# Gated cross-attention and MLP: second 256 tokens as seven block products on 128-token blocks

### What is the reference?

```python
# x: (2, 1024, 256), ctx: (2, 77, 256); layernorm without weights
def xattn(query, key, key_mask):                # dim 256
    q = query @ Wq.T + bq
    k, v = split(key @ Wk.T + bk)
    attn = softmax(where(key_mask, -inf, q @ k.T))
    return (attn @ v) @ Wfc.T + bfc
def ffn(x):                                     # k0, k1, k2 are booleans, read as +1 / -1
    h = s0 * concat([x, -x]) @ sign(k0)         # 512 -> 1024
    h = relu(h) * 2
    h = s1 * (h @ sign(k1))                     # 1024 -> 1024
    h = relu(h) * 2
    return s2 * (h @ sign(k2))                  # 1024 -> 256
x = x + tanh(g_xattn) * xattn(layernorm(x), ctx, mask)
x = x + tanh(g_ffn) * ffn(layernorm(x))
```

### Which lines change?

The second 256 tokens of the first chunk no longer go through `mlp` but through `transformed_chunk` with c = 0, as blocks of 128 tokens: two blocks of tokens, two halves of the features, seven block products of 4 x 8 matmuls with 128 columns. A group there is one PSUM bank of four tiles by 128 tokens, where c > 0 has two groups of two tiles by 256. S1 and S2 are made by VectorE during the first 256 tokens, S3 and S4 by GpSimd, S4 after the low half of T1. The Newton correction of the output scale goes from VectorE to GpSimd in all chunks. The order of small operations on VectorE and ScalarE for c = 0 is a new one.

```diff
+        def groups(c):
+            return range(1 if c == 0 else Q)
+        def step_of(c):
+            return Q if c == 0 else 1
+        def width_of(c):
+            return HALF // 2 if c == 0 else HALF
+        def tiles_in(c, q):
+            return slice(0, KH // 2) if c == 0 else slice(2 * q, 2 * q + 2)
+        def group(c, q):
+            return slice(None), tiles_in(c, q), slice(0, width_of(c))
...
         @block.gpsimd
+            def correct_out_scale(c, halves):
+                s, unit = span(halves), unit_count(c, halves)
+                pool.wait_ge(norms.guess_done, unit)
+                pool.wait_ge(norms.aggregated, unit)
+                nc.gpsimd.tensor_scalar(correction[:, 0, s], norms.mean_var[:, s, 1], 1.0, EPS, ALU.mult, ALU.add)
+                n = then(nc.gpsimd.tensor_tensor(correction[:, 1, s], norms.guess[:, s], norms.guess[:, s], ALU.mult))
+                pool.wait_ge(pool_step, n)
+                n = then(nc.gpsimd.tensor_tensor(correction[:, 2, s], correction[:, 0, s], correction[:, 1, s],
+                                                 ALU.mult))
+                pool.wait_ge(pool_step, n)
+                n = then(nc.gpsimd.tensor_scalar(correction[:, 3, s], correction[:, 2, s], -0.5, 1.5,
+                                                 ALU.mult, ALU.add))
+                pool.wait_ge(pool_step, n)
+                pool.wait_ge(out_gate_done, 1)
+                nc.gpsimd.tensor_scalar(out_scale[:, c, s], correction[:, 3, s], out_gate[:, 2:3], 1.0,
+                                        ALU.mult, ALU.mult).then_inc(out_scale_done, 1)
...
-            sums = [("S1", second[:, 0:KH // 2], second[:, KH // 2:], ALU.add),
-                    ("S2", S["S1"], first[:, 0:KH // 2], ALU.subtract),
-                    ("S3", first[:, 0:KH // 2], second[:, 0:KH // 2], ALU.subtract),
-                    ("S4", first[:, KH // 2:], S["S2"], ALU.subtract)]
...
+            for part in both:
+                correct_out_scale(0, [part])
+            pool.wait_ge(S_done["S2"], KH // 2)
+            for k in range(KH // 2):
+                nc.gpsimd.tensor_tensor(S["S3"][:, k], first[:, k], second[:, k],
+                                        ALU.subtract).then_inc(S_done["S3"], 1)
+
+            for c in range(NC):
                 hi, lo = operand["B11"]
-                for q in range(Q):
+                for q in groups(c):
                     pool.wait_ge(operand_hi["B11"], pair_count(c, q))
...
                 for name in ("T2", "T3", "T4", "T1"):
...
+                if c == 0:
+                    for k in range(KH // 2):
+                        nc.gpsimd.tensor_tensor(S["S4"][:, k], first[:, KH // 2 + k], S["S2"][:, k],
+                                                ALU.subtract).then_inc(S_done["S4"], 1)
                 for name in ("C11", "C21", "C22", "C12"):
...
+                    if name == "C11" and c + 1 < NC:
+                        correct_out_scale(c + 1, both)
         @block.vector
...
                     if halves and n == (11 if part is None else 12):
-                        residual(next_c, halves, value_scale(next_c, halves))
-                    if part == 0 and n == 8:
-                        correct_out_scale(0, [0])
-                    if halves and n == (12 if part == 0 else 13):
+                        scale_step = value_scale(next_c, halves)
+                        dve.wait_ge(W1_done, 2 * KH - len(ACT_PIECES))
+                        V.tensor_tensor(S["S1"][:], W1[:, 1, 0:KH // 2], W1[:, 1, KH // 2:],
+                                        ALU.add).then_inc(S_done["S1"], KH // 2)
+                        residual(next_c, halves, scale_step)
+                    if n == 12:
                         normalise(next_c, halves)
-                        correct_out_scale(next_c, halves)
-                if halves:
-                    split_lo(next_c, halves)
+                dve.wait_ge(S_done["S1"], KH // 2)
+                V.tensor_tensor(S["S2"][:], S["S1"][:], W1[:, 0, 0:KH // 2],
+                                ALU.subtract).then_inc(S_done["S2"], KH // 2)
+                split_lo(next_c, halves)
+                dve.wait_ge(x_in[1], 16)
+                variance(queries, 1, both)
...
             mlp(0, 0, 0, [1])
-            mlp(0, 1, 1, both)
-            for c in range(1, NC):
+            for c in range(NC):
                 transformed_chunk(c, c + 1 if c + 1 < NC else None)
         @block.tensor
...
+                def block_product(name, weights, features):
+                    for u in groups(c):
+                        pe.wait_ge(bank_free[name], pair_count(c, u))
+                        for m, tile in enumerate(range(KH // 2)[tiles_in(c, u)]):
+                            for i, ready in enumerate((operand_hi, operand_lo)):
+                                for k in range(KH // 2):
+                                    if m == 0 and k % 2 == 0:
+                                        pe.wait_ge(ready[features], pair_count(c, 0 if c == 0 else k // 2))
+                                    last = nc.tensor.matmul(product_ps(c, name, u)[:, m],
+                                                            weights[:, k, tile * P:(tile + 1) * P],
+                                                            operand[features][i][:, k, 0:width_of(c)],
+                                                            start=(k == 0 and i == 0),
+                                                            stop=(k == KH // 2 - 1 and i == 1))
+                        last.then_inc(product_mm, step_of(c))
...
+                if c == 0:
+                    transpose_probs(n, both)
                 pe.wait_ge(S_done["S2"], KH // 2)
...
+                block_product("P6", S["S2"], "T2")
+                if c == 0:
+                    attend_values(n, both)
...
+                block_product("P7", S["S3"], "T3")
...
+                block_product("P4", A22, "T4")
+                block_product("P5", S["S1"], "T1")
                 pe.wait_ge(S_done["S4"], KH // 2)
...
+                block_product("P3", S["S4"], "B22")
```

More of the change, by code:

```diff
@@ L407, in _ @@
                 for name in ("T2", "T3", "T4", "T1"):
                     hi, lo = operand[name]
-                    for q in range(Q):
+                    for q in groups(c):
                         pool.wait_ge(operand_hi[name], pair_count(c, q))
-                        nc.gpsimd.tensor_tensor(lo[:, pair(q)], diff[name][:, pair(q)], hi[:, pair(q)],
-                                                ALU.subtract).then_inc(operand_lo[name], 1)
+                        nc.gpsimd.tensor_tensor(lo[group(c, q)], diff[name][group(c, q)], hi[group(c, q)],
+                                                ALU.subtract).then_inc(operand_lo[name], step_of(c))
@@ L471, in mlp @@
                         root(norms, next_c, halves)
-                if halves:
-                    split_hi(next_c, halves)
+                split_hi(next_c, halves)
+                root(queries, 1, both)
             def transformed_chunk(c, n):
@@ L479, in relu_block, with keep_block, block_hi @@
                     act.wait_ge(block_mm, block_count(c, name, q))
-                    return nc.scalar.activation(dst[:, pair(q)], block_ps(name, q), ACT.Relu)
+                    return nc.scalar.activation(dst[group(c, q)], block_ps(c, name, q), ACT.Relu)
+                def keep_block(dst, name, q):
+                    relu_block(dst, name, q).then_inc(relu_done, step_of(c))
+                def block_hi(name):
+                    for q in groups(c):
+                        relu_block(operand[name][0], name, q).then_inc(operand_hi[name], step_of(c))
@@ L482, in difference_hi @@
                 def difference_hi(name):
-                    for q in range(Q):
+                    for q in groups(c):
                         act.wait_ge(diff_done[name], pair_count(c, q))
-                        nc.scalar.activation(operand[name][0][:, pair(q)], diff[name][:, pair(q)],
-                                             ACT.Copy).then_inc(operand_hi[name], 1)
+                        nc.scalar.activation(operand[name][0][group(c, q)], diff[name][group(c, q)],
+                                             ACT.Copy).then_inc(operand_hi[name], step_of(c))
@@ L489, in keep_first_product @@
                 def keep_first_product(u):
                     act.wait_ge(product_mm, product_count(c, "P1", u))
-                    nc.scalar.activation(p1[:, pair(u)], product_ps("P1", u), ACT.Copy).then_inc(p1_done, 1)
+                    nc.scalar.activation(p1[group(c, u)], product_ps(c, "P1", u),
+                                         ACT.Copy).then_inc(p1_done, step_of(c))
                 def split_total(name):
-                    for u in range(Q):
+                    for u in groups(c):
+                        kept = total[name][group(c, u)]
@@ L512, in transformed_chunk @@
[L512 to L518, removed]
```

(164 more changed lines are left out.)

126 lines of the change are left out of this document (51 added, 75 removed).

### Where does the old version spend its time?

How to read it: one execution, slowest core, us unless ns; L and a number is a source line. 1 busy time by engine, 2 the same in 40 slices (tenths; PEclk the granted TensorE clock), 3 DMA queues, 4 the chain that set the end, 5 groups by cost and what they waited for, 6 DMA issues and landing times.

```text
span 194.2 us, 4156 instructions
## 1 busy us (share of the span) xinstructions
PE 189.0 (97%) x1631; PEld 165.6 (85%) x1631; DVE 132.6 (68%) x327; ACT 97.4 (50%) x224; POOL 101.4 (52%) x114
## 2 busy tenths in 40 slices
PE   7999999999998999999999999999999999999994
PEld 3978888988986888998898889998898888888883
DVE  1686999768587679946985479937984177443531
ACT  4564641443605289750565289750564379604620
POOL 3577993366653447950364047950354048942640
PEclk9999999999999999999999999999999999999999
DMA  5999400000000020000000110000000110000002
GB/s 185 348 414 413 168 2 3 0 0 5 0 0 3 20 88 5 0 3 0 0 0 3 45 67 0 0 5 2 0 3 0 68 43 0 0 3 0 3 28 80
DMA packets 3907, 9.75 MB, mean 50 GB/s; under 512 B 432, under 2 KB 1328, under 8 KB 3888
## 3 DMA queue, kind: packets, MB, share of 16 engines
q1 hardware_dynamic: 3312, 8.44, 11.5%
q10 hardware_dynamic: 576, 1.05, 1.5%
HBM read 7.39 MB, written 2.10 MB: 49 GB/s over the span
## 4 chain that ended last, share of the span: by engine, by line
PE 93%; DVE 3%; ACT 1%; issue 1%; DVEq 0%
PE hid L1049 38%; PE hid L971 12%; PE aux L1102 11%; PE hid L1037 11%; PE aux L1016 4%; PE aux L894 3%; PE hid L936 3%; PE aux L917 3%; PE aux L1142 2%; PE aux L929 2%; PE hid L1120 1%; PE hid L1110 1%; DVE x_sb L676 1%; PE aux L1110 1%; DVE xn L689 1%; PE aux L909 1%
## 5 line engine op out<-in xcount | busy, mean ns | idle before, releaser
L417 POOL TENSOR_TENSOR h_lo<-diff_T,h_hi 128x512 f16<-128x512 f32 x18 | 20.8, 1164 | 32.3 <-ACT diff_T L500 32.3
L411 POOL TENSOR_TENSOR T_lo<-diff_T,T_hi 128x512 f16<-128x512 f32 x24 | 26.9, 1159 | 9.6 <-ACT T_hi L486 9.6
L1049 PE MATMUL hid<-T_hi,S 128*128 128x256 f16 x144 | 21.6, 273 | 0.0
L1049 PE MATMUL hid<-T_lo,S 128*128 128x256 f16 x144 | 21.6, 273 | 0.0
L498 ACT ACTIVATE h_hi<-diff_T 128x512 f16<-128x512 f32 x18 | 11.3, 628 | 15.4 <-DVE diff_T L783 15.3
L1037 PE MATMUL hid<-nT_hi,W 128*128 128x256 f16 x96 | 18.3, 273 | 0.0
L1037 PE MATMUL hid<-nT_lo,W 128*128 128x256 f16 x96 | 18.3, 273 | 0.0
L971 PE MATMUL hid<-h_hi,W 128*128 128x256 f16 x128 | 16.6, 273 | 0.0
L971 PE MATMUL hid<-h_lo,W 128*128 128x256 f16 x128 | 16.6, 273 | 0.0
L405 POOL TENSOR_TENSOR h_lo<-r,h_hi 128x512 f16<-128x512 f32 x6 | 7.0, 1159 | 18.1 <-ACT h_hi L506 18.1
L1049 PEld LDWEIGHTS hid<-T_lo,S 128*128 128x128 f16 x144 | 14.1, 98 | 1.6
(11 more groups left out here) (169 smaller groups left out, 452.3 us busy)
## 6 DMA issues: line engine op xcount, KB each, us to landing
k_sb<-k SPq DMA_DIRECT2D x3, 512.0 KB, 8.8
xT_sb<-xT SPq DMA_DIRECT2D x3, 512.0 KB, 13.1
x_sb<-x SPq DMA_DIRECT2D x3, 512.0 KB, 12.3
out<-x_sb SPq DMA_DIRECT2D x3, 512.0 KB, 2.6
xT_sb<-xT SPq DMA_DIRECT2D x2, 256.0 KB, 7.4
out<-x_sb SPq DMA_DIRECT2D x4, 128.0 KB, 1.9
wfc_bfc_sb<-wfc_bfc ACTq DMA_DIRECT2D x1, 384.0 KB, 7.4
wkT_sb<-wkT ACTq DMA_DIRECT2D x1, 256.0 KB, 3.6
```

Source lines behind the costliest of these rows:

```text
L411: nc.gpsimd.tensor_tensor(lo[:, pair(q)], diff[name][:, pair(q)], hi[:, pair(q)], ALU.subtract).then_inc(operand_lo[name], 1)
L417: nc.gpsimd.tensor_tensor(h2[1][at], total[name][:, pair(u)], h2[0][at], ALU.subtract).then_inc(out_lo[name], 1)
L1049: last = nc.tensor.matmul(product_ps(name, u)[:, m], weights[:, k, column:column + P], operand[features][i][:, k], start=(k == 0 and i == ...
```

### How long did it take before?

| what | value |
|---|---|
| time, median of three | 196.1 us (196.07 to 196.62) |
| the profiled execution's own time | 196.06 us |
| its span | 194.2 us |
| TensorE matmul (PE) busy | 189.0 us, 97% |
| TensorE weight load (PEld) busy | 165.6 us, 85% |
| VectorE (DVE) busy | 132.6 us, 68% |
| GpSimd (POOL) busy | 101.4 us, 52% |
| ScalarE (ACT) busy | 97.4 us, 50% |
| PE share of the chain that ended last | 93% |

### What was expected?

TensorE was taken to bound the kernel, working almost without a gap. A 1.7 us matmul gain against work added on VectorE and GpSimd put the next chunk at 68 instead of 66.0; sum 196.1 + 1.6 = 197.7 us, range 194.8 to 201.0.

### Faster or slower?

Run time stayed within half a per cent, up by 0.44%.

The changed kernel takes 197.33 us (197.0 to 197.42) against 196.5 us for the kernel before in the same rounds: a ratio of 1.0044, with a 95% interval of 1.0032 to 1.0056. It is slower by about 0.87 us.

A forecast was written before the change was run, and what follows sets the result against it.

The forecast's parts named there:

- The matmuls: TensorE, second layer: 128 matmuls of 256 columns (14.0 us) become 224 of 128 at 0.055 us (12.3 us), gaining 1.7 us.
- S1 ahead of the residual: VectorE's sum S1 stands before the residual and normalisation that the transposes at 36.7 us need: 1 to 2 us of delay.
- GpSimd's chain as what sets the end: GpSimd's low halves, S4 and corrections, 15.0 us without a gap from T2 at about 49 us, end the stage.
- the wait that was foreseen: On GpSimd after T2, in the stage of the second 256 tokens: T3 waits behind softmax work; no size given.
- Where the end was put: Last low half near 67 us, then half of the last output tile, 0.9 us: next chunk at 68 instead of 66.0.
- VectorE's corrections go to GpSimd, both off the path: Later chunks change little, as the output-scale corrections move between engines off the path; no size given.

### Why was the prediction right in its time and wrong in its main step?

**The main cause.** The changed kernel is 0.87 us slower because the seven block products save TensorE 1.3 us in the stage of the second 256 tokens, and new waits of 2.1 us more than consume it. The waits are for VectorE, which prepares what the products and the output need and whose operations on small tiles in part stand still until a running GpSimd operation ends. What brings VectorE beside those operations are the weight sums S3 and S4 on GpSimd, and the low halves (the second 16-bit part of each activation) that GpSimd makes right behind them. With S3 alone left out the stage was 1.44 us shorter, with S4 alone 1.00, with both 2.46 (1.44 + 1.00 = 2.44, so the two add). With both out the kernel was 1.3 us faster than the kernel before (194.59 against 195.92 us, ratio 0.9926), about what the matmuls save. These runs leave part of the computation out, so the 1.3 us isn't a kernel to be had.

**The time.** 197.7 us was forecast and 197.33 measured, slower by 0.87 us where 1.6 was expected. The prediction's own steps put the next chunk at 68 instead of 66.0 us, which is 2.0; its sum uses 1.6 and gives no step for the difference. That the time came out so near is in part luck, as the wait that makes the kernel slower is not the one in the sum.

**The matmuls: right.** The prediction took 0.055 us for a matmul of 128 columns, arguing from 32-bit weight loads of 191 ns that hide behind matmuls 109 ns apart. Measured: 96 matmuls from 54.31 to 59.67 us, 55.8 ns each, with a new weight load for every one. The Trainium skill (TensorE: Matmul & The Clock Gate, Back-to-back issue gap) gives about 81 ns for a sustained stream at 128 columns and about 56 for an isolated one; this trace shows the second in a sustained stream, and the measurement decides. The matmuls of the second layer fell from 14.0 to 12.5 us, 1.5 where 1.7 was expected.

**S1 ahead of the residual: wrong.** A delay of 1 to 2 us before the transposes was expected; the sum S1 took 1.22 us and the transposes were not held up (normalisation done at 36.53, transposes at 36.79, TensorE busy until then). In the kernel before, VectorE's scaling operation at the same place took 1.17 us and its correction at 27.5 us took 2.06, both beside GpSimd work; in the changed kernel the scaling took 0.23 and the correction was gone, and S1 took their room. With S1 and S2 left out, and S3 kept at its place, the stage was 26.23 us long, as with them.

**GpSimd's chain as what sets the end: wrong, and this is the step that failed.** The prediction let the stage end when GpSimd has worked through its low halves, S4 and corrections: 15.0 us of work from T2 (the first of four differences of activations to be used) at 49 us, with a wait of T3 behind softmax work, so near 67. As a description that came close: from the low half of T2 at 47.93 to the end of the last low half at 66.02 GpSimd had 14.9 us of work and 3.1 us of gaps. As a cause it failed. The largest gaps, 1.99 us after the low half of T2 (the wait that was foreseen) and 0.62 us later on, were waits for data that VectorE's queue had held up. Leaving out S4 took 4.5 us of work from GpSimd and shortened the stage by only 1.00 us; leaving out S3 started GpSimd's next operation no earlier (43.70 against 43.64 us), yet shortened the stage by 1.44 us. The sums cost time through the operations of VectorE beside them, a wait that the prediction doesn't have: a four-column operation took 1.01 us beside S3 and 0.16 without it, and two normalisations 2.33 us beside S4 and the low half behind it, and 0.73 without S4. The Trainium skill (SBUF — State Buffer, Who interferes with whom) says that a VectorE instruction with two SBUF inputs contends with a GpSimd instruction that reads SBUF, that one in a 2-port mode contends with GpSimd too, and that the ports that they share are locked exclusively; this trace agrees, as VectorE's operations ended at 43.56 and 44.89 us where GpSimd's beside them ended at 43.55 and 44.80, while an addition with one of its inputs in PSUM took 0.66 us beside S4.

**Where the end was put: nearly right, for another reason.** The last low half was expected near 67 us and was done at 66.02. Half of the last output tile did follow it, but that low half waited for C12, the last block of the products' result, whose addition VectorE made at 62.78, and not for GpSimd to work through its chain.

**"VectorE's corrections go to GpSimd, both off the path": right for the later chunks, of which it was said, but the stage itself was left out.** The three later chunks took the same time before and after, 125.52 and 125.53 us. In the stage of the second 256 tokens the prediction counted the corrections as 1.2 us on GpSimd and put no price on leaving them on VectorE. With the corrections back on VectorE the kernel took 201.34 us (before: 195.92), 4.4 us more than the changed kernel by the ratios 1.0267 and 1.0044. The four small operations took 2.3 us there, two of them behind GpSimd's low halves, directly ahead of the addition on which the end of the stage hangs; after the pauses of TensorE that followed, its granted clock was 0.56 to 0.58 from 68 to 72 us, which is some 1.5 us of the loss. In the changed schedule the move to GpSimd is what keeps the loss small.

**The limit inside the stage.** With 1.8 us of matmuls taken out of the first two products, the third still started 10.03 us after the stage began, as in the changed kernel. TensorE no longer sets the pace there. What stays open: whether S3 put into GpSimd's idle time at 31 to 36 us would have brought the gain without leaving work out; S1 on VectorE at 32.0 us and the normalisation at 35.8 us would then stand beside it, and it wasn't tried.

### What carries over to other kernels?

Saving matmuls by a scheme of sums pays only if the engines that make the sums have room in that stage; look at what each product waits for, and not at the busy share of the matmul engine. When GpSimd works through long operations, look beside them for VectorE operations on SBUF tiles whose time is several times that of their twins elsewhere, and compare the end with the end of the GpSimd operation: such a wait lies in VectorE's queue and is charged to nobody. A small piece of work can be worth moving because of what stands behind it in the queue.

### What was not expected of the hardware?

Operations of 0.15 to 0.3 us on four to 77 columns lasted 1.0 to 1.1 us beside a GpSimd operation of 1.16 us; the statistics on VectorE at the same time did not (four in 1.40 us beside S3, four in 1.41 us beside S4). Taking 1.8 us of matmuls out of the first two products made the kernel slower (1.0104 times the kernel before, against 1.0044 for the changed kernel): after pauses of 0.94, 0.82 and 1.12 us between 45 and 50.3 us the granted clock was 0.67 over 50 to 55 us, and groups of four matmuls took 0.63 us instead of 0.39.
